# The context and the first keys weights ahead of x at the head of four attention layers

## The diff under test

The four context chunks are issued ahead of x with the first query weights, the masks and the tokens. The two pieces of unit 0's keys (`FIRST = 2`) come ahead of the queries in the list of steps, and two pieces fewer behind them. The splits of the context and of the first values weights move from behind the queries to ahead of the whole list on ScalarE and VectorE; on VectorE they stay behind `tokens_and_masks` and the three early bias steps. The one warming matmul behind the first queries goes.

```diff
-WARM_UP, WARM_UP_AGAIN = 5, 1
+WARM_UP = 5
...
-    {"queries": "4100", "scores": "30000000", ...
+    {"queries": "2100", "scores": "30000000", ...
...
+FIRST = 2
...
+    steps.extend(fill[:FIRST])
+    del fill[:FIRST]
     for layer, (to_transpose, to_attend) in enumerate(LAGS):
...
             first_quarter = QW
+            for c in range(CTC):
+                sp.dma_start(first[:, c], io["ctxT_wk"][c]).then_inc(sems[f"dma_ctx{c}"], 16)
             sp.dma_start(x_wq[:, 0, :, 0:S + first_quarter], io["xT_wq"]).then_inc(sems["dma_x_wq"], 16)
             sp.dma_start(masks[:], io["masks"]).then_inc(sems["dma_masks"], 16)
             sp.dma_start(tok_i[:], io["tokens"]).then_inc(sems["dma_masks"], 16)
-            for c in range(CTC):
-                sp.dma_start(first[:, c], io["ctxT_wk"][c]).then_inc(sems[f"dma_ctx{c}"], 16)
             sp.dma_start(wv_raw[0][:], io["wv"][0]).then_inc(sems["dma_wv0"], 16)
...
                     piece(NUMBER[step])
-                    if step == ("queries", 0, 0):
-                        warm_up(WARM_UP_AGAIN)
...
+            split_context()
+            split_values_weights(0)
             scored = None
             for step in ORDER:
...
                     piece(NUMBER[step])
-                    if step == ("queries", 0, 0):
-                        split_context()
-                        split_values_weights(0)
-                    elif step == ("values", 0, 0):
+                    if step == ("values", 0, 0):
                         split_keys_weights(1)
...
             for k in range(EARLY_STEPS):
                 token_bias(0, k)
+            split_context()
+            split_first_weights()
             scored = None
             for step in ORDER:
...
                     piece(NUMBER[step])
-                    if step == ("queries", 0, 0):
-                        split_context()
-                        split_first_weights()
```

## The computation

```python
for layer in (0, 1, 3):                        # per batch element
    q, k, v = x @ Wq, ctx @ Wk, ctx @ Wv       # 256->1024, 512->1024, 512->1024
    logits = q @ k.T / 8 + col_bias            # 16 heads; col_bias: -20*(1-mask) in two pairs of token columns
    x = softmax(logits) @ v @ Wo + bo + x
```

## The kernel as it stood

| what | before |
|---|---|
| time, median of 3 runs (range) | 229.67 us (229.58 to 230.16) |
| the profiled execution | 229.34 us |
| spans of its cores 0 to 7 | 225.1, 227.1, 225.6, 226.7, 226.7, 226.5, 226.2, 225.2 us |
| busy: PE, DVE, ACT, POOL | 96%, 69%, 57%, 37% of the span |
| chain that ended last: PE, DVE, DMA | 88%, 4%, 2% |
| core 1, first matmul of the queries (L407), after 4.29 us from the issue of x | 5.03 us |
| core 1, first matmul of the keys (L365) | 8.33 us |
| core 1, mean DMA share and rate from 12 to 18 us | 1.01 to 1.09, 290 to 401 GB/s |

### Profiler output for the unedited kernel

One profiled execution on the slowest core, in us unless ns is written; L12 is line 12 of the kernel. 1 busy time (PEld: TensorE's weight loads), 2 busy tenths in 40 slices (PEclk: granted clock), 3 DMA queues, 4 the chain that ended last, 5 costly groups with the idle time before them and its releaser, 6 DMA issues.

```text
span 226.7 us, 4428 instructions; the slowest of 8 cores (225.1 to 227.1 us)
## 1 busy us (share of the span) xinstructions
PE 218.4 (96%) x1538; PEld 194.2 (86%) x1538; DVE 157.0 (69%) x460; ACT 128.3 (57%) x336; POOL 83.6 (37%) x117
## 2 busy tenths in 40 slices
PE   5899999999999999999999999999999899999994
PEld 5568999899899998899988898888888799888792
DVE  0637588974799435758668865598898259778981
ACT  2344577763766324479557456379676327546660
POOL 1016556844356131149957250027772600000000
PEclk9999999999999999999999999999999999999999
DMA  5999999963201971002523303000000000000000
GB/s 101 253 319 318 265 252 308 325 231 97 93 18 74 253 228 77 4 0 95 186 93 95 93 0 93 4 0 3 0 0 1 3 0 4 0 0 3 0 0 20
DMA packets 8292, 22.16 MB, mean 98 GB/s; under 512 B 880, under 2 KB 3808, under 8 KB 7888
## 3 DMA queue, kind: packets, MB, share of 16 engines
q1 hardware_dynamic: 8272, 21.90, 32.1%
HBM read 21.78 MB, written 0.11 MB: 97 GB/s over the span
## 4 chain that ended last, share of the span: by engine, by line
PE 88%; DVE 4%; DMA 2%; issue 2%; ACT 2%; POOL 1%; SPq 1%; DVEq 0%; ACTq 0%
PE bank L357 52%; PE bank L483 10%; PE bank L468 7%; PE bank L525 5%; PE bank L407 4%; PE bank L365 4%; DMA first<-in_ctxT_wk 2%; PE bank L500 2%; PE bank L461 1%; DVE pT_lo L669 1%; PE bank L432 1%; PE bank L379 1%; POOL probs L866 1%; ACT pT_hi L549 1%; ACT probs L592 1%
## 5 line engine op out<-in xcount | busy, mean ns | idle before, releaser
L845 POOL TENSOR_TENSOR wv_lo<-wv_raw,wv_hi 128x256 fp32r<-128x256 f32 (+1 forms) x46 | 34.3, 776 | 32.0 <-ACT wv_hi L549 32.0
L357 PE MATMUL bank<-wv_hi,ctxT_hi 128*125 128x256 f32 (+1 forms) x140 | 42.0, 300 | 0.1
L845 POOL TENSOR_TENSOR wk_lo<-wk_raw,wk_hi 128x256 fp32r<-128x256 f32 (+1 forms) x45 | 33.6, 777 | 22.2 <-ACT wk_hi L549 22.1
L357 PE MATMUL bank<-wv_lo,ctxT_hi 128*125 128x256 f32 (+1 forms) x140 | 39.6, 283 | 0.0
L357 PE MATMUL bank<-wv_hi,ctxT_lo 128*125 128x256 f32 (+1 forms) x140 | 39.6, 283 | 0.0
L592 ACT ACTIVATE probs<-probs,neg_max 112x375 f32<-112x375 f32 x64 | 38.2, 605 | 0.0
L549 ACT ACTIVATE pT_hi<-bank 125x336 fp32r<-125x336 f32 x64 | 25.5, 446 | 16.3 <-PE bank L483 16.3
L357 PE MATMUL bank<-ctxT_hi,wk_hi 128*128 128x376 f32 x92 | 32.7, 355 | 0.0
L669 DVE TENSOR_TENSOR pT_lo<-bank,pT_hi 125x336 fp32r<-125x336 f32 x64 | 29.6, 501 | 3.7 <-ACT pT_hi L549 3.5
L357 PE MATMUL bank<-ctxT_lo,wk_hi 128*128 128x376 f32 x92 | 30.8, 335 | 0.0
L357 PE MATMUL bank<-ctxT_hi,wk_lo 128*128 128x376 f32 x92 | 30.7, 333 | 0.0
(11 more groups left out here) (97 smaller groups left out, 448.2 us busy)
## 6 DMA issues: line engine op xcount, KB each, us to landing
wv_raw<-in_wv SPq DMA_DIRECT2D x11, 512.0 KB, 4.5
wk_raw<-in_wk SPq DMA_DIRECT2D x11, 512.0 KB, 6.2
wo<-in_wo SPq DMA_DIRECT2D x3, 1024.0 KB, 13.6
x_wq<-in_wq SPq DMA_DIRECT2D x2, 1024.0 KB, 10.2
first<-in_ctxT_wk SPq DMA_DIRECT2D x4, 316.0 KB, 6.9
x_wq<-in_wq SPq DMA_DIRECT2D x1, 768.0 KB, 12.2
wv_raw<-in_wv_wide SPq DMA_DIRECT2D x1, 640.0 KB, 5.6
rows_in<-in_rows SPq DMA_DIRECT2D x1, 560.0 KB, 18.0
```

Source lines behind the costliest of these rows:

```text
L357: last = nc.tensor.matmul(dst, lhs(a, c), rhs(b, c), start=(i == 0), stop=(i == total - 1))
L845: return nc.gpsimd.tensor_tensor(dst, raw, hi.bitcast(F32), ALU.subtract)
```

## A guess before measuring

Start bound by TensorE's first keys on core 1, by the next keys weights' landing on core 0; afterwards VectorE's chain ends 0.66 us earlier, kept to the end: about 0.6 off 229.67, so 229.1 us, 8 in 10 between 228.2 and 230.0.

## On the chip

Run time went up by 0.56%.

| what | before | after |
|---|---|---|
| time, median of 11 runs each, taken together | 230.16 us | 231.59 us |
| ratio, with its 95% interval | | 1.0056 (1.0039 to 1.0073) |
| profiled execution | 229.34 us | 231.71 us |
| spans of cores 0 to 7 | 225.1 to 227.1 us | 228.9, 227.6, 228.0, 228.7, 229.0, 227.2, 228.1, 228.5 us |
| mean granted clock of the cores | 0.998 to 1.000 | 0.984 to 0.993 |

What follows compares the result with a forecast made beforehand.

Steps and rivals of the forecast that it cites:

- the gain that was forecast: Whole kernel: about 0.6 us off 229.67 us; faster by over 0.3% with chance 0.43.
- the first keys would start near 5 us and end near 13.4: TensorE at the start: with the first context chunk landing where x does now, the first keys end 3.3 us earlier.
- the 8.39 us of these keys: TensorE on core 1 before the change: time for the first keys, from 8.33 us.
- this gain is capped: TensorE up to the second values piece's v_lo: at most 1.87 us (20.81 - 18.94), first values weights still landing near 14.0.
- the tokens would land at 11.2 to 12.3 us: Transfers at the start: tokens, landing at 5.44 us before, land behind the context and x at 11.2 to 12.3.
- VectorE needs 8.35 us from the tokens' landing: VectorE up to the second values piece's v_lo: 8.35 us in one piece, ending at 20.15, 0.66 us earlier on core 1.
- cores whose keys ended early before have 2 us to spare: Cores like core 0: they lose by the same VectorE chain, but have 2 us to spare.
- what is won by then is kept to the end: Behind the second values piece's v_lo: the gain lasts to the end, since PE holds 88% of the chain.
- The way to the slower side: Start: tokens land after 12.5 or VectorE's idle gaps return, chain past 21.2 on slowest core, 230.1 us; slower, chance 0.20.
- the 11.8 that the sum used: VectorE at the start: taken as the start in us of its 8.35 us of work, which then ends at 20.15.

## Looking back

### Why the prediction was wrong

The prediction was 229.1 us, a little faster; the kernel became 0.56% slower, 231.59 against 230.16 us.

The main cause is TensorE's clock. The change makes TensorE early for work whose data are not there and makes VectorE late, and behind the idle time that both leave on TensorE the granted clock falls from 2.4 to 1.2 GHz. In nine executions of the changed kernel, 52 of 72 cores show a mean clock below 0.997; their spans are 228.03 us in the mean, those of the 20 others 226.65, so a core with a fall took 1.38 us longer. With nothing changed but warming matmuls in the idle time, the clock held on 40 of 40 cores and the ratio to the kernel before was 1.0001 (0.9979 to 1.0023). So the fall of the clock is the loss, and the gain that was forecast, 0.6 us or a ratio of 0.9974, did not come with the clock held either. An estimate from the spans: 52/72 of 1.38 us is 1.0 us, of the 1.3 us by which the mean span grew (226.3 us for the kernel before in a later session, 227.65 for the changed one); the rest goes to VectorE's lateness.

Point by point:

- That the first keys would start near 5 us and end near 13.4 instead of 16.7: they started at 4.0 to 4.6 us and on the slowest core ended near 11.2, as the clock rose while they ran. Right for the start. The end came sooner because the prediction took the 8.39 us of these keys as fixed, and they depend on TensorE's pace: in the kernel before, the slowest core loaded weights for them every 0.63 us from 9.12 to 14.13 us and then five times in 1.45 us, while core 0 loaded four in 0.93 us from the first on and was through after 5.77 us.
- That this gain is capped, since the first values weights land near 14.0 as ever: they were taken up at 12.2 to 14.5 us. Right, but the prediction took the time between for harmless. On the slowest core it is 2.48 us of standing still, the first half of the idle time.
- That the tokens would land at 11.2 to 12.3 us and hold up VectorE: VectorE took them up at 10.7 to 12.4. Right. With the tokens transferred first again, the rest of the change left in place, the kernel took 0.9978 (0.9944 to 1.0011) of the time before; with only the context's splits put ahead of the tokens' steps on VectorE, 1.0010 (0.9988 to 1.0031). Either takes the loss away, so the late tokens at the head of VectorE's list opened the second half of the idle time.
- That VectorE needs 8.35 us from the tokens' landing to the low part of the second values piece, ending at 20.15: a term that was too small. On the slowest core it went from 12.36 to 21.66, 9.30 us, with VectorE busy for 8.83. The context's splits now run beside GpSimd's split of the values weights, which they did not do before, and VectorE's own split of these weights starts in the middle of GpSimd's and no longer just ahead of it: one of the context's four took 1.07 us and not 0.55, that of the values weights 1.20 and not 0.69, about 1.03 us in all, of which neighbours that overlap hide a part. So VectorE won nothing by then: the second values piece, which waits for it, began at 18.83 us on the slowest core, against 18.10 before.
- That cores whose keys ended early before have 2 us to spare: wrong. In the profiled executions core 0, at 225.1 us the shortest before, lost 2.66 us at the start of the second values piece (16.18 to 18.84) and took 228.9 us, about as long as the slowest.
- That what is won by then is kept to the end, as TensorE holds 88% of the chain: this is the step that failed most. It took the work behind as of fixed length. From the start of the second values piece to the next unit's keys it was 5.97 us on the slowest core before and 7.17 after, because TensorE ran at half clock in it.

The way to the slower side that the prediction named, VectorE's chain ending past 21.2 us and a time of 230.1, came about (21.66 us on the slowest core), in part because VectorE took up the tokens at 12.36 and not at the 11.8 that the sum used, in part by the longer stretch behind them; but it, too, had no term for the clock, and the time lies 1.5 us above it.

The Trainium skill (TensorE: Matmul & The Clock Gate, Part 1) states that TensorE has two clock states, 1.2 GHz when it has been idle and 2.4 GHz when it has been busy. The trace agrees: in the changed kernel like groups of eight query matmuls took 1.04 us where the granted clock was 1.00 and 2.05 us where it was 0.50.

Open is what decides on a core whether the clock falls. With warming matmuls in the wait behind VectorE alone it was kept on 9 of 12 cores, with them in the wait for the values weights alone on 18 of 20, without them on 20 of 72.

### What to carry to other kernels

Before work is moved ahead, find out what stands behind it: if its followers' data come no earlier, TensorE's gain turns into idle time, and such waits can cost the clock on top of their length. An engine that works through a list in order, as VectorE here, is held up whole by the first wait in it, so steps on late inputs, such as the tokens here, belong behind what TensorE waits for. And read the granted clock of a stretch, and the length of like matmuls in it, ahead of busy shares: a TensorE that is busy all the time behind an idle stretch may be busy at half pace.

### What the runs showed of the hardware

The clock can fall behind a single wait: on core 3 of the changed kernel it fell while the first values piece ran, behind one wait of 1.77 us that followed keys and queries from 4.03 to 12.15 us. TensorE's windows there:

```profile
9.00:11.00 2.00, 2.00 (x8) 1.00 1.06 310
11.00:13.00 2.00, 1.15 (x9) 1.00 0.94 314
13.00:15.00 2.00, 1.08 (x5) 0.94 1.01 316
15.00:17.00 2.00, 1.90 (x5) 0.50 0.99 311
17.00:19.00 2.00, 0.27 (x1) 0.50 1.06 328
```

On a core of the run with warming matmuls ahead of the first values piece alone, a wait of 2.55 us, behind which the clock stayed at 1.00, left TensorE busy for 1.45 of 4 us. So in these runs the length of a wait alone did not settle whether the clock fell.

In these traces TensorE starts the program at half pace, and the column of the granted clock does not show it. On core 1 of the kernel before, that column reads 1.00 from 4 to 6 us and from 18 to 20 us alike, but the same eight query matmuls took:

```profile
5.03 2.05 PE L407 MATMUL bank<-x_wq 128*128 128x112 f32 x8 [1.00 <-DMA x_wq<-in_xT_wq]
...
19.70 1.04 PE L407 MATMUL bank<-x_wq 128*128 128x112 f32 x8
```

VectorE and GpSimd hold each other up. The low parts of the context on core 0 of the changed kernel, which run beside GpSimd's split in part (durations in ns, shortest, median and longest):

```profile
L670 DVE TENSOR_TENSOR ctxT_lo<-first,ctxT_hi x4: 544/808/1076, 14.7 to 16.7; 128x376 fp32r<-128x376 f32 x4
```

In the kernel before, all four took 540 to 552 ns on this core. There VectorE's split of the values weights started just ahead of GpSimd's and took 692 ns, and it was one of GpSimd's two that lasted longer, 1227 ns against 722. The Trainium skill (SBUF — State Buffer, Who interferes with whom) says that a VectorE instruction with two inputs in SBUF contends with a GpSimd instruction that reads SBUF; the trace agrees, these subtractions have two such inputs, and the longest lasted twice as long.
